# Attention scores in fp32 on 32-row strips of TensorE instead of a three-part bf16 split

### What is the reference?

```python
# x: (16, 1024, 256) f32; H = 16 heads of DH = 16
xn = layernorm(x)
q, k, v = split(xn @ w_qkv.T + b_qkv)              # per head, then rotary on q and k
scores = einsum('bhtd,bhsd->bhts', q, k) / sqrt(16)
scores = where(causal, scores, -inf)
probs = softmax(scores, axis=-1)
attn = einsum('bhts,bhsd->bhtd', probs, v) @ w_out.T + b_out
mid = xn @ lora_A
gate = softmax(xn @ router_w.T + router_b).astype(bf16)
ffn = xn @ base_w.T + base_b + 2 * einsum('bsr,erd,bse->bsd', mid, lora_B, gate)
out = x + attn + ffn
```

### Which lines change?

The split into parts, the casts, the left-overs and the stacks go. The rotated q and k go to DRAM once as fp32 and come back so that each head of a quad has 32 partitions of its own: 16 rows and, for the second scores, a 17th for the maximum (ones on the k side). Score matmuls are fp32 over 16 or 17 rows, issued for two heads at a time, each head into a bank of its own. Seven of the PSUM banks become one tensor, a `MAX` operation takes two neighbouring banks, and one reduction covers both. The mask is added by four bf16 matmuls of 32 rows per head, of 128, 96, 64 and 32 columns. Each quad of each sequence has tiles of its own, so loads wait for no earlier scores. The warm-up is 16 fp32 matmuls instead of 32 bf16 ones. The order of `MAX` operations in the slots is listed anew.

```diff
+FIRST_WAVES = [[(2, 0), (0, 0)], [(1, 0)], [(3, 0)], [(5, 0)], [(5, 1)], [(6, 1), (4, 1)], [(4, 0)], [(6, 0)], [(7, 0)], [(7, 1)]]
+OTHER_WAVES = [[(2, 0), (0, 0)], [(1, 0), (5, 1)], [(3, 0)], [(6, 1), (4, 1)], [(4, 0)], [(5, 0)], [(6, 0)], [(7, 0)], [(7, 1)]]
...
+        WAVES += [(_q, _pair, _w) for _w in _list for _pair in range(PAIRS)]
...
     if s < ALL_SLOTS:
-        for a in range(2):
-            yield "score", 0, a
-            if banks:
-                yield "MAX", 0, banks.pop(0)
+        yield "score", 0, 0
+        if banks:
+            yield "MAX", 0, banks.pop(0)
     yield "pv", 0, 0
...
-        parts = [sb(f"parts{n}", [P, PARTS, 2, HALF], bf16) for n in range(2)]
-        qs = [sb(f"qs{g}", [MROWS, QH, T], bf16) for g in range(QUADS)]
-        ks = [sb(f"ks{g}", [MROWS, QH, T], bf16) for g in range(QUADS)]
+
+        qs = [sb(f"qs{n}", [P, T]) for n in range(B * QUADS)]
+        ks = [sb(f"ks{n}", [P, T]) for n in range(B * QUADS)]
...
+                for h in range(QH):
+                    for dst, qk in ((qs[n], 0), (ks[n], 1)):
+                        sp.dma_start(dst[h * TILE:h * TILE + DH, cols], heads_dram[b][hg, qk, h0 + h, :, cols]).then_inc(stack_landed[n], 16)
...
             def max_bank(n):
...
+                for i, c in blocks:
+                    w, key0 = width_of(i, c), c * HALF
+                    diag = key0 + w == (i + 1) * P
+                    for t in range(2):
+                        h = 2 * pair + t
+                        rows = slice(h * TILE, h * TILE + DH)
+                        last = nc.tensor.matmul(banks[:, PLACE[OPERATION["MAX", 0, n]][t], at:at + w], qs[q][rows, i * P:(i + 1) * P],
+                                                ks[q][rows, key0:key0 + w], start=True, stop=not diag)
                     if diag:
-                        last = nc.tensor.matmul(bank[:, (k + 1) * w - P:(k + 1) * w], identb[:], maskb[:], start=False, stop=True)
+
+                        for m in range(QH):
+                            for t in range(2):
+                                h = 2 * pair + t
+                                rows = slice(h * TILE, (h + 1) * TILE)
+                                last = nc.tensor.matmul(banks[:, PLACE[OPERATION["MAX", 0, n]][t], at + w - P + m * TILE:at + w], identb[rows, m, :],
+                                                        maskb[rows, 0:P - m * TILE], start=False, stop=m == QH - 1)
...
+            def score_banks(s):
...
-                    last = nc.tensor.matmul(ps[:, at:at + w], ks[g][0:MROWS, h, jj * P:(jj + 1) * P], qs[g][0:MROWS, h, t0 + f:t0 + HALF], start=True, stop=True)
-                last.then_inc(scored, 1)
+                    for t in range(2):
+                        if n == 0:
+                            wait_exp_bank(2 * s + t)
+                        h = 2 * pair + t
+                        rows = slice(h * TILE, h * TILE + MROWS)
+                        last = nc.tensor.matmul(banks[:, EXP_BANK[2 * s + t], at:at + w], ks[q][rows, jj * P:(jj + 1) * P],
+                                                qs[q][rows, t0 + f:t0 + HALF], start=True, stop=True)
...
+                for i, c in blocks:
+                    w = width_of(i, c)
+                    last = nc.vector.tensor_reduce(pmax[:, 2 * pair:2 * pair + 2, i, c], banks[:, first:first + 2, at:at + w], AX, ALU.max)
+                    at += w
+                last.then_inc(max_reduced, 1)
```

More of the change, by code:

```diff
@@ L21 @@
 NML = R + E
[L22 to L25, removed]
+PAIRS = QH // 2
+TILE = P // QH
+STACK_DMAS = 2 * QH
+MROWS = DH + 1
 MASKED = -1e30
-ONES_BF16_PAIR = 0x3F803F80
 GROUPS = 2
@@ L54, with width_of @@
 assert NHALF % PT_RING == 0 and NHALF % EXP_RING == 0
[L57 to L71, removed]
+def width_of(block, chunk):
+    return (min(block + 1, HBLK) if chunk == 0 else block + 1 - HBLK) * P
+FIRST_WAVES = [[(2, 0), (0, 0)], [(1, 0)], [(3, 0)], [(5, 0)], [(5, 1)], [(6, 1), (4, 1)], [(4, 0)], [(6, 0)], [(7, 0)], [(7, 1)]]
+OTHER_WAVES = [[(2, 0), (0, 0)], [(1, 0), (5, 1)], [(3, 0)], [(6, 1), (4, 1)], [(4, 0)], [(5, 0)], [(6, 0)], [(7, 0)], [(7, 1)]]
+WAVES = []
+for _q in range(QUADS * B):
+    _list = FIRST_WAVES if _q == 0 else OTHER_WAVES
+    if _q == 0:
+        WAVES += [(_q, _pair, _w) for _w in _list[:3] for _pair in range(PAIRS)] + [(_q, _pair, _w) for _w in _list[3:] for _pair in range(PAIRS)]
+    else:
+        WAVES += [(_q, _pair, _w) for _w in _list for _pair in range(PAIRS)]
+ALL_MAX = len(WAVES)
+QUAD_END = [max(n for n, w in enumerate(WAVES) if w[0] == q) + 1 for q in range(QUADS * B)]
+QUAD_START = [min(n for n, w in enumerate(WAVES) if w[0] == q) for q in range(QUADS * B)]
+NMAX0 = 3 * PAIRS
+PIECES = [(0, (0,), NMAX0), (0, (1,), QUAD_END[0])] + [(q, (0, 1), QUAD_END[q]) for q in range(1, QUADS * B)]
 def last_piece(q):
@@ L80, in rows_landed_at @@
     g = PIECES[p][0] % QUADS
-    return 16 * PARTS * sum(1 for n in range(p + 1) if PIECES[n][0] % QUADS == g)
+    return 16 * QH * sum(1 for n in range(p + 1) if PIECES[n][0] % QUADS == g)
 def stack_landed_at(q, first_half):
     b, g = divmod(q, QUADS)
-    return 16 * STACK_DMAS * (1 if first_half else b + 1 + (g == 0))
+    return 16 * STACK_DMAS * (1 if first_half or g or b else 2)
 PROLOGUE = [
-    ("stats", 0, 0), ("stats", 0, 1), ("norm", 0, 0), ("norm", 0, 1), ("stats", 0, 2), ("stats", 0, 3), ("norm", 0, 2), ("T", 0, 0), ("left1", 0, 0),
[3 rows of a table removed]
@@ L215, with places @@
 PRO_RING = RING + EXP_RING
-BANK = [n % PRO_RING if n < NPRO else (n - NPRO) % RING if n < NTAIL else (n - NTAIL) % (RING - 1) if n < NEND else (n - NEND) % RING
-        for n in range(len(OPERATIONS))]
+def places():
+    found, at = [], 0
+    for n, (kind, _, _) in enumerate(OPERATIONS):
+        if n in (NPRO, NTAIL, NEND):
+            at = 0
+        ring = PRO_RING if n < NPRO else RING if n < NTAIL else RING - 1 if n < NEND else RING
+        size = 2 if kind == "MAX" else 1
+        if size == 2:
+            at += at % 2
+        if at + size > ring:
+            at = 0
+        found.append(tuple(range(at, at + size)))
+        at = (at + size) % ring
+    return found
+PLACE = places()
 EXP_BANKS = list(range(RING, PRO_RING))
@@ L222, with last_user @@
 EXP_BEFORE = [max((m for m in range(n) if EXP_BANK[m] == EXP_BANK[n]), default=None) for n in range(2 * ALL_SLOTS)]
-BANK_BEFORE = [max((m for m in range(n) if BANK[m] == BANK[n]), default=None) for n in range(len(OPERATIONS))]
+def last_user(bank, before):
+    return max((m for m in range(before) if bank in PLACE[m]), default=None)
+BEFORE = [sorted({m for bank in PLACE[n] if (m := last_user(bank, n)) is not None}) for n in range(len(OPERATIONS))]
 FILLED = [sum(1 for m in range(n + 1) if OPERATIONS[m][0] != "MAX") for n in range(len(OPERATIONS))]
@@ L236, in turn, with turn_of_c @@
     return sum(1 for (k, *_), n in ORDER.items() if k == kind and n <= ORDER[kind, b, idx])
+def turn_of_c(s):
+    return sum(1 for n in range(s + 1) if REGIONS[n % NREG][0] == "C")
 def product_turn(b, u):
@@ L242, in product_turn, with attention_ffn_block @@
     return units.index(("rotated", b, u)) + 1
-def attention_ffn_block(nc, x_in, wqk_in, bqk_in, wv_in, bvb_in, br_in, base_in, wout_in, lora_in, bo_in, bb_in, cos_in, sin_in, ones_in, out):
-    f32, bf16, u32 = mybir.dt.float32, mybir.dt.bfloat16, mybir.dt.uint32
+def attention_ffn_block(nc, x_in, wqk_in, bqk_in, wv_in, bvb_in, br_in, base_in, wout_in, lora_in, bo_in, bb_in, cos_in, sin_in, out):
+    f32, bf16 = mybir.dt.float32, mybir.dt.bfloat16
     ALU, ACT, AX = mybir.AluOpType, mybir.ActivationFunctionType, mybir.AxisListType.X
@@ L250, in attention_ffn_block @@
     out_blocks = out.rearrange("b (n p) d -> b p n d", p=P)
-    parts_dram = [nc.dram_tensor(f"parts{b}_dram", (GROUPS, 2, GH, PARTS, DH, T), bf16, kind="Internal").ap() for b in range(B)]
+    heads_dram = [nc.dram_tensor(f"heads{b}_dram", (GROUPS, 2, GH, DH, T), f32, kind="Internal").ap() for b in range(B)]
     rsum_dram = nc.dram_tensor("rsum_dram", (2, QH, HALF), f32, kind="Internal").ap()
@@ L275, in attention_ffn_block @@
         identf = sb("identf", [P, P])
-        identb = sb("identb", [P, P], bf16)
+        identb = sb("identb", [P, QH, P], bf16)
         maskb = sb("maskb", [P, P], bf16)
@@ L307, in attention_ffn_block @@
         rmax = sb("rmax", [P, QH, BLK])
-        mres = sb("mres", [QH * BLK, P])
-        mrow = sb("mrow", [QH * BLK, PARTS, P], bf16)
+        mrow = sb("mrow", [QH * BLK, P])
         pt = [sb(f"pt{n}", [P, HALF]) for n in range(PT_RING)]
@@ L315, in attention_ffn_block @@
         sc = sb("sc", [P, T])
-        half_mres = oc[0:QH, 0, 0:HALF]
-        half_mrow = oc[:, 1, :].bitcast(bf16)[0:QH, 0:PARTS * HALF].rearrange("p (c t) -> p c t", c=PARTS)
+        half_mrow = oc[0:QH, 1, 0:HALF]
         bb = sc[:, 0:D]
         gm = [sc[:, D:D + BLK * E * R].rearrange("p (i e r) -> p i e r", e=E, r=R), xn[0][:].rearrange("p m (i e r) -> p (m i) e r", e=E, r=R)]
```

(200 more changed lines are left out.)

86 lines of the change are left out of this document (37 added, 49 removed), and 34 rows, old and new, of tables (MAX_COUNTS, PROLOGUE, SLOT_TASKS).

### Where does the old version spend its time?

The page is one execution under the profiler, slowest core; times in us unless marked ns, Lnnn a source line. Parts: engine busy times, 40 slices in busy tenths (PEclk is TensorE's granted clock), DMA queues, the critical chain, the costliest instruction groups (busy, mean ns, idle before and its releaser), DMA issues.

```text
span 377.8 us, 6414 instructions; the slowest of 8 cores (369.9 to 377.8 us)
## 1 busy us (share of the span) xinstructions
PE 339.8 (90%) x2207; PEld 170.8 (45%) x2207; DVE 270.3 (72%) x506; ACT 192.5 (51%) x376; POOL 132.8 (35%) x256
## 2 busy tenths in 40 slices
PE   4995779788948999999997998879999999999997
PEld 4464333336526454544432434322655544454364
DVE  4794898998845878977995897656787789642213
ACT  2131114372315774755674885564364577657940
POOL 4220344585021463576256622301340033144130
PEclk9886858998997999999998999996999999999999
DMA  7976235022290065041751093886501100210103
GB/s 187 287 189 163 64 60 109 7 80 50 56 148 16 3 111 93 25 143 29 111 89 30 14 151 81 216 121 128 107 10 44 44 4 10 78 33 8 39 0 114
DMA packets 25320, 30.72 MB, mean 81 GB/s; under 512 B 4580, under 2 KB 17212, under 8 KB 25276
## 3 DMA queue, kind: packets, MB, share of 16 engines
q1 hardware_dynamic: 25288, 30.31, 37.0%
HBM read 19.65 MB, written 8.50 MB: 75 GB/s over the span
## 4 chain that ended last, share of the span: by engine, by line
PE 64%; DMA 12%; DVE 11%; SPq 6%; issue 3%; POOL 2%; ACT 1%; ACTq 0%; DVEq 0%
PE pv_ps L802 15%; PE exp_ps L777 13%; PE max_ps L744 9%; PE max_ps L675 5%; DVE pmax L1078 5%; DMA rsum_dram<-su_inv 4%; DMA qs<-parts_dram 4%; PE misc L744 3%; PE max_ps L719 3%; SPq L544 3%; PE max_ps L706 2%; PE max_ps L746 2%; PE max_ps L682 2%; DMA sc<-rsum_dram 1%; DVE rot L1023 1%
## 5 line engine op out<-in xcount | busy, mean ns | idle before, releaser
L956 ACT ACTIVATE pt<-exp_ps 128x512 f32<-128x512 f32 x276 | 149.8, 598 | 96.8 <-PE exp_ps L777 96.0
L1078 DVE TENSOR_REDUCE pmax<-max_ps 128x1 f32<-128x512 f32 (+3 forms) x218 | 134.1, 652 | 35.3 <-PE max_ps L746 26.8
L777 PE MATMUL exp_ps<-qs,ks 99*128 99x512 bf16 (+3 forms) x368 | 101.1, 335 | 2.9 <-DMA qs<-mrow 1.7
L1228 POOL TENSOR_SCALAR_AFFINE_SELECT pt<-pt 128x256 f32<-128x256 f32 (+1 forms) x160 | 57.7, 367 | 124.1 <-ACT pt L956 120.7
L744 PE MATMUL max_ps<-ks,qs 96*128 96x512 bf16 (+3 forms) x277 | 85.8, 345 | 16.7 <-DMA qs<-parts_dram 12.6
L802 PE MATMUL pv_ps<-pt,v_aug 128*17 128x512 f32 (+3 forms) x768 | 79.7, 502 | 3.2 <-POOL pt L1228 2.6
L777 PEld LDWEIGHTS exp_ps<-qs,ks 99*128 99x128 bf16 x368 | 32.9, 100 | 47.8 <-ACT pt L956 18.2
L1078 DVE TENSOR_REDUCE pmax<-misc 128x1 f32<-128x512 f32 (+3 forms) x75 | 49.0, 653 | 5.7 <-PE misc L744 4.3
L744 PEld LDWEIGHTS max_ps<-ks,qs 96*128 96x128 bf16 x277 | 28.0, 102 | 53.0 <-issue 14.9
L746 PE MATMUL max_ps<-maskb,identb 128*128 128x128 bf16 x185 | 37.5, 229 | 0.0
L802 PEld LDWEIGHTS pv_ps<-pt,v_aug 128*17 128x17 f32 x768 | 15.6, 96 | 33.5 <-issue 24.4
(11 more groups left out here) (151 smaller groups left out, 355.2 us busy)
## 6 DMA issues: line engine op xcount, KB each, us to landing
parts_dram<-parts SPq DMA_DIRECT2D x24, 256.0 KB, 3.1
ks<-parts_dram SPq DMA_DIRECT2D x42, 128.0 KB, 4.7
qs<-parts_dram SPq DMA_DIRECT2D x7, 384.0 KB, 9.1
x<-x_in_dram SPq DMA_DIRECT2D x8, 256.0 KB, 9.1
qs<-parts_dram SPq DMA_DIRECT2D x7, 256.0 KB, 6.4
oc<-oev SPq DMA_DIRECT2D x56, 32.0 KB, 2.1
sc<-rsum_dram SPq DMA_DIRECT2D x14, 128.0 KB
out_dram<-x SPq DMA_DIRECT2D x6, 256.0 KB, 2.3
```

Source lines behind the costliest of these rows:

```text
L777: last = nc.tensor.matmul(ps[:, at:at + w], ks[g][0:MROWS, h, jj * P:(jj + 1) * P], qs[g][0:MROWS, h, t0 + f:t0 + HALF], start=True, stop= ...
L956: nc.scalar.activation(pt[n % PT_RING][:], all_banks[EXP_BANK[n]][:], ACT.Exp, scale=SCORE_SCALE).then_inc(exped, 1)
L1078: nc.vector.tensor_reduce(pmax[:, heads[0]:heads[-1] + 1, i, c], bank_of(OPERATION["MAX", 0, n])[:, 0:len(heads) * w].rearrange("p (h w) - ...
L1228: nc.gpsimd.affine_select(out=blocks, in_=blocks, compare_op=ALU.is_ge, fill=0.0, base=0, pattern=[[0, n], [1, P]], channel_multiplier=-1) ...
```

### What were the times without the change?

| | |
|---|---|
| time, median of 3 | 386.84 us (377.13 to 387.61) |
| span of the profiled execution, slowest core | 377.8 us (cores 369.9 to 377.8) |
| PE busy | 339.8 us (90%) |
| DVE busy | 270.3 us (72%) |
| ACT busy | 192.5 us (51%) |
| POOL busy | 132.8 us (35%) |
| mean granted TensorE clock, core shown | 0.931 |
| DMA | 25320 packets, 30.72 MB |

### What was expected?

The prediction took TensorE, busy 90% of the span, as the bound and summed its time: 380 + 43 (scores) + 15 (masks) - 18 (prologue), about 420 us. It predicted 418 us, range 372 to 470.

### Faster or slower?

New time over old: 1.825, so slower.

The kernel after takes 687.97 us (median of 4, 687.2 to 688.27) against 381.99 us for the kernel before in the same comparison (median of 4, 376.8 to 387.61). The ratio is 1.825, with a 95% interval of 1.822 to 1.829. The forecast was 418 us with a range of 372 to 470. In some executions the cores of one die show a lower clock and a longer span than those of the other, whatever the kernel; where that bears on a number, the cores of the other die are named beside it.

What follows compares the result with a forecast made beforehand.

Steps and rivals of the forecast that it cites:

- With three at once on average, the 127 us become about 170: TensorE scores and maxima: fp32 pairs of heads overlapping threefold on average take about 170 us; fourfold 127, twofold 254.
- the 0.87 of the forecast: TensorE scores: a pair of heads alone overlaps twofold and costs 0.87 us, where two bf16 matmuls cost 0.44.
- About 15 us more: TensorE masks: four short matmuls per head and block, 1,024 in all against 256, add about 15 us.
- 12 to 18 us: Prologue before the first maxima: no casts, left-overs or three-part stacks, a gain put at 12 to 18 us.
- VectorE off the path: VectorE maxima: fewer and longer, 0.15 us of fixed cost saved on each of some 110, off TensorE's path.

### Why was the prediction wrong?

**Main cause, missed altogether: the clock.** The forecast was 418 us, the time 688.0. It took the 380 us of before and added or took off TensorE work at full clock (+43 for scores, +15 for masks, -18 for a shorter prologue), with prices from a steady stretch before; that the clock itself could change by the edit was put at nothing, without a reason. After, the mean granted clock is 0.646 (before: 0.931), with long stretches at 0.50, one of them with TensorE at work for 59.2 of 60 us. The full-clock work, span times clock, rose from 352 to 444 us. At the clock of before, 444 us would have been 477 us; the other 210 of the 309 us by which the span grew are the clock. That the rows occupied by the scores bring it down was shown apart from the rest of the change: with nothing altered in the kernel before but that its score matmuls read 16 rows of the stack and not 96 or 99, it took 563.9 us against 383.3, at a clock of 0.65. The other way, with the fp32 score matmuls of the new kernel stretched over all 128 rows, so that no two heads overlap, the clock was 0.99, and 70% more full-clock work (754 us) took only 11% more time (762.7 us). And 144 added full-array matmuls that compute nothing of use made the new kernel faster, 674.2 us against 688.0, at 0.91 to 0.94. With 64 rows in the kernel before the clock still fell, to 0.729 on the slowest core and 503 to 506 us.

The Trainium skill, "TensorE: Matmul & The Clock Gate", section "What's actually happening", has the clock gated by how busy the array has been recently, between 1.2 and 2.4 GHz. The two levels agree with this trace (0.50 and 1.00 over whole stretches). That busy in this sense isn't the engine's busy share is what the runs show: 97% busy at 0.646.

**"With three at once on average, the 127 us become about 170": too hopeful.** Full-clock work rose by 92 us, where the terms of the forecast made 40. One pair of heads of 512 columns takes 0.96 us, on two of the four 32-row strips, and not the 0.87 of the forecast. Four heads passed together where the score matmuls next in order lay on the other two strips, which the program's order has at 106 of 184 places. Taking 6 us for the masks and none for the prologue off the 92, the scores went from about 127 to about 213 us, 2.4 at once (four times 127 over 213, an estimate). That order sets a part of this is shown by the new kernel with 32 of its 73 couples of maxima operations swapped (a couple is the same blocks for the one pair of heads and for the other), so that 152 of the 184 places differ: 424 us of full-clock work against 444 on core 0, and 629.4 us of time. There, scores and maxima of all four strips pass in 1.07 us, 3.2 times faster than one by one. The Trainium skill, "TensorE: Matmul & The Clock Gate", section "Measured speedup vs the span model", gives 3.07 times for four row strips of 512 columns; this trace agrees, with 3.2. But 1.07 us for four heads isn't less than four bf16 matmuls at 0.22 us each, so full overlap would at best have kept the score work of before.

The swap saved 58 us of time where 20 us of work account for 31 at the old clock. The clock rose as well, to about 0.70 on seven of eight cores. That it rose because more rows were in use together fits the other runs, but isn't shown apart.

**"About 15 us more" for masks: sign right, size too large.** The eight mask matmuls for two heads pass in 0.16 us (131.55 to 131.71); 128 such groups make 20 us, against 14 before, an estimate from this one group.

**"12 to 18 us" from a shorter prologue: did not come.** The parts, casts and stacks went, and DMA fell from 30.72 to 20.38 MB. But 7.14 us of fills on GpSimd now stand ahead of the first layer norm, which gets its `rstd` at 11.02 us and not at 5.44, and from there TensorE's projections fill the time to the first maxima. Those start at 35.8 us (34.8 before), the first scores at 61.2 (54.7). The scores are late also because the clock was 0.50 from 50 to 60 us. That such fills delay the start one for one is shown by the run over all 128 rows, which has eight more of them ahead of the layer norm: `rstd` at 18.19 us and the first maxima at 43.5, 7.2 and 7.7 us later. Without any, the first maxima of the new kernel would have started some 5.6 us earlier, at about 30 (an estimate from the two `rstd` times), so the fills took a part of the 12 to 18 us and not the whole.

**VectorE off the path: right.** Two banks reduce in 1,224 ns against 2 x 681, its busy time fell from 270.3 to 244.7 us, and none of it shows in the time.

The direction was forecast right, and the bound, TensorE, too. The reason given, more TensorE work, covers a third of the loss, 99 of 309 us, and that third was itself put at less than half of its size.

### What carries over to other kernels?

Before cutting the rows of a matmul, price it at half clock as well: look in the trace at how much full-array work is left around it. Afterwards, multiply spans by granted clock to split the loss into work and clock. If strips are used, all four should run together, which needs neighbours in program order on different strips; two at once was the worst of both here, slow in passes and slow in clock. No run here shows four at once throughout, nor that it would hold the clock: with 152 of 184 places in the right order the clock was still 0.70. Splitting fp32 into bf16 parts stacked over 96 rows, which looks like extra work, took 0.44 us for two heads where two strips took 0.96, at a mean clock of 0.93.

### What did the runs show of the hardware?

- The granted clock was 0.50 over 60 and 120 us on end with TensorE 99 to 100% busy, when the scores and maxima, the larger part of its time, read 16 or 17 rows. It wasn't a matter of fp32: bf16 matmuls of 16 rows did it too (0.65 on average).
- With 64 rows the same program ran on different cores of one chip at mean clocks from 0.729 to 0.911, 501.8 to 424.7 us; with 16 rows (0.644 to 0.663) and with all 128 (0.991 on all) the cores agree.
- With fp32 matmuls on different strips the first records of all of them start together and the second ones half a microsecond later (four at 121.69 to 121.70 us, four at 122.22 to 122.23 in the run with swapped couples), though the program issues them one matmul after the other.
- Useless work on the whole array can shorten a kernel: 14 us here for 144 matmuls.
- Four matmuls of 512 columns on four strips took 0.98 to 1.07 us together, two on two strips 0.96 us, at granted clock 1.00.
